# Pairwise products of 32 embeddings on one core: 7 stores a tile with rows of 7 to 30 KB instead of 21, and one buffer of turned x filled in two halves

## The chip, the cores and the metric

The kernel runs on one core of a Trainium2 chip. Times are device microseconds (us) of that core, the median of several executions. The engines are named as in the profile: PE is TensorE's matmul, PEld its weight load, DVE is VectorE, ACT is ScalarE, POOL is GpSimd, SP is SyncE, which here issues transfers only. All transfers run on 16 DMA engines.

## The reference

```python
# x: [4096, 32, 64] float32; W: [496, 64, 64] float32; PAIRS: all (i, j) with i < j, in order
v_i = x[:, PAIRS[:, 0], :]
v_j = x[:, PAIRS[:, 1], :]
proj = einsum('bpe,pfe->bpf', v_i, W)
y = proj * v_j                       # [4096, 496, 64]
```

Each of the 496 pairs of fields has its own 64 x 64 matrix; field i's vector is multiplied by it, and the product elementwise by field j's vector. The output has 520 MB, x 33.6 MB, W 8.1 MB (8.4 MB as it is laid out for the chip).

## The kernel before, in words

A tile is 128 batch rows, which lie on the 128 partitions; there are 32 tiles. The first and the last are written out, the thirty between them run in a loop whose body holds two. W is loaded once and stays: fields 2g and 2g+1 form group g, the even field's matrices in partitions 0 to 63, the odd field's in 64 to 127, so that two matmuls of 64 rows run side by side on PE.

For a tile, ACT issues the load of x into one of two row buffers (L178). PE turns the 16 groups (L206, 16 transposes of 128 x 128), ACT copies them out of PSUM into `x_turned` (L184, two copies of 8 groups), and they are the stationary operands of the matmuls. The turn for tile t+1 is made during tile t, before its step 15, so `x_turned` has two buffers.

A tile's matmuls are cut into steps (`STEPS`, 20 of them, and the step of the turn). A step has an even and an odd unit, each of up to 1024 columns, which fill one PSUM slot of two banks each. There are four slots, used as two pairs in turn: PE fills one pair (L238 the even unit, L246 the odd) while DVE empties the other. DVE multiplies a unit by x and writes it into `stage` (L283), then counts `unit_done`. The turn takes a pair of slots as a step does. `wait_for_slot` lets PE overwrite a slot when the unit of two steps back is done, or the turned x is copied.

A tile's output rows of 126,976 bytes leave in 21 stores (`STORE_FIELDS`): one for each of the fields 0 to 15, and five for the rest. A store has 128 rows, one a partition, of 3,840 to 7,936 bytes. SP issues it as soon as its last unit is done (L156). The stage has 14 slots of 7,936 bytes a partition, used in a ring; DVE waits on a slot's semaphore (`stored`) before it writes there for a later store, until that slot's last store has landed. The order on every engine is that of the program; nothing is scheduled by costs. The names [waits ...] below are these semaphores.

Of the kernel before, what the change touches and what calls it, by code (L numbers as in the profile page):

```python
# [10 lines left out]
P = 128  # L11
BATCH, FIELDS, EMBED = 4096, 32, 64
TILES = BATCH // P
# [12 lines left out]
SLOT_COLS = 2 * BANK  # L26
SLOT_PAIRS = SLOT_COLS // EMBED
STEP_PAIRS_OF_SLOTS = 2

# [9 lines left out]
def plan_steps():  # L39

    steps = []
    for g in range(8):
# [11 lines left out]
UNITS = 2 * N  # L55

TURN_BEFORE = 15
assert (N + 1) % STEP_PAIRS_OF_SLOTS == 0
# [11 lines left out]
assert 2 * STORES % STAGES == 0  # L70
STAGE_TURNS = 2 * STORES // STAGES

# [7 lines left out]
LAST_UNIT_OF_STORE = [unit_of_store(k) for k in range(STORES)]  # L80
STORES_IN_ORDER = sorted(range(STORES), key=lambda k: LAST_UNIT_OF_STORE[k])

# [14 lines left out]
def build(nc, x, wt, out):  # L97
    with ExitStack() as ctx:  # L98
# [21 lines left out]
        unit_done = sem("unit_done")  # L120
        stored = [sem(f"stored{s}") for s in range(STAGES)]

# [8 lines left out]

        def slot_pair(s):

            at = 2 * ((s + (s >= TURN_BEFORE)) % 2)
            return slots[at], slots[at + 1]

        TURN_SLOTS = [slots[2 * (TURN_BEFORE % 2)], slots[2 * (TURN_BEFORE % 2) + 1]]
        FIRST_TURN_SLOTS = [slots[2], slots[3]]

        def stage_of(k, buffer):  # L140
            return (buffer * STORES + k) % STAGES

        def stores_before(t, buffer, k):

            return (t - buffer) * (STAGE_TURNS * 8) + 16 * ((buffer * STORES + k) // STAGES)

# [3 lines left out]
        @block.sync  # L150
        def _(sp):
            def tile(t, buffer, first, last):
                for k in STORES_IN_ORDER:
                    sp.wait_ge(unit_done, t * UNITS + LAST_UNIT_OF_STORE[k] + 1)  # L154
                    a, n = STORE_START[k], STORE_COLS[k]
                    sp.dma_start(out[bass.ds(t * P, P), a:a + n], stage[:, stage_of(k, buffer), 0:n]) \  # L156
                        .then_inc(stored[stage_of(k, buffer)], 16)
# [6 lines left out]
            for s in range(STAGES):  # L164
                uses = sum(stage_of(k, b) == s for k in range(STORES) for b in range(2)) * (TILES // 2)
                sp.wait_ge(stored[s], 16 * uses)

# [7 lines left out]
        @block.scalar  # L175
        def _(act):
            def load_x(t, buffer):
                act.dma_start(x_rows[:, buffer, :], x[bass.ds(t * P, P), :]).then_inc(x_landed[buffer], 16)  # L178

            def evacuate_turned(t, buffer, from_slots):  # L180
                for half in range(2):
                    act.wait_ge(half_turned, 2 * t + half + 1)
                    a = half * GROUPS // 2
                    nc.scalar.activation(  # L184
                        x_turned[:, buffer, a:a + GROUPS // 2, :],
                        from_slots[half][:, :].rearrange("p (g b) -> p g b", b=P), COPY) \
                        .then_inc(x_turned_ready, 1)

            def tile(t, buffer, first, last):
                if not last:  # L190
                    if not first:

                        act.wait_ge(unit_done, t * UNITS)
                    load_x(t + 1, 1 - buffer)
                    evacuate_turned(t + 1, 1 - buffer, TURN_SLOTS)

            load_x(0, 0)
            evacuate_turned(0, 0, FIRST_TURN_SLOTS)
            over_tiles(act, tile)

        @block.tensor
        def _(pe):
# [7 lines left out]
            def wait_for_slot(t, s, half, first, last):  # L210

                before = s - 4 if last and s - 2 == TURN_BEFORE else s - 2
                if before == TURN_BEFORE:
                    pe.wait_ge(x_turned_ready, 2 * (t + 1) + half + 1)
                elif before >= 0:
                    p = before - (before > TURN_BEFORE)
                    pe.wait_ge(unit_done, t * UNITS + 2 * p + half + 1)
                elif not first:
                    pe.wait_ge(unit_done, (t - 1) * UNITS + 2 * (before + N) + half + 1)  # L220

            def multiply(t, buffer, p, first, last):
                s = p + (p >= TURN_BEFORE)
                even, odd = (pieces(side) for side in STEPS[p])
                even_slot, odd_slot = slot_pair(p)
                if p == 0:

                    pe.wait_ge(x_turned_ready, 2 * t + 2)
# [4 lines left out]
                for n in range(max(len(even), len(odd))):  # L233
                    if n == 0:
                        wait_for_slot(t, s, 0, first, last)
                    if n < len(even):
                        i, col, wcol, cols = even[n]
                        done = nc.tensor.matmul(even_slot[:, col:col + cols], x_turned[0:EMBED, buffer, i // 2, :],  # L238
                                                w[0:EMBED, wcol:wcol + cols], start=True, stop=True)
                        if n == len(even) - 1:  # L240
                            done.then_inc(even_multiplied, 1)
                    if n == 0:
                        wait_for_slot(t, s, 1, first, last)
                    if n < len(odd):
                        i, col, wcol, cols = odd[n]
                        done = nc.tensor.matmul(odd_slot[:, col:col + cols], x_turned[EMBED:P, buffer, i // 2, :],  # L246
                                                w[EMBED:P, wcol:wcol + cols], start=True, stop=True)
                        if n == len(odd) - 1:
                            done.then_inc(odd_multiplied, 1)

            def tile(t, buffer, first, last):
                for p in range(N):
                    if p == TURN_BEFORE and not last:
                        pe.wait_ge(x_landed[1 - buffer], x_landings(t + 1, 1 - buffer))
                        for half in range(2):
# [6 lines left out]
            for half in range(2):  # L262
                turn(0, half, FIRST_TURN_SLOTS[half])
            over_tiles(pe, tile)

        @block.vector
        def _(dve):
            def tile(t, buffer, first, last):
                dve.wait_ge(x_landed[buffer], x_landings(t, buffer))
                opened = set()  # L270
                for p in range(N):
                    for half in range(2):
                        multiplied = (even_multiplied, odd_multiplied)[half]
                        dve.wait_ge(multiplied, t * N + p + 1)  # L274
                        slot, col = slot_pair(p)[half], 0
                        for i, j, pairs in STEPS[p][half]:
                            k, n = STORE_OF_FIELD[i], pairs * EMBED
                            if k not in opened:
                                opened.add(k)
                                if not first or k >= STAGES:  # L280
                                    dve.wait_ge(stored[stage_of(k, buffer)], stores_before(t, buffer, k))  # L281
                            a = (first_pair(i) + j - i - 1) * EMBED - STORE_START[k]
                            done = nc.vector.tensor_tensor(stage[:, stage_of(k, buffer), a:a + n],  # L283
                                                           slot[:, col:col + n],
                                                           x_rows[:, buffer, j * EMBED:j * EMBED + n], MULT)
# [26 lines left out]
```

## Time and profile before

| what | value |
|---|---|
| median of 3 runs | 1370.84 us (1370.83 to 1371.69) |
| the profiled execution, its own time | 1372.38 us |
| its span, first to last instruction | 1370.3 us |
| PE, DVE, ACT busy | 92%, 87%, 5% of the span |
| DMA | 562.20 MB in 103,689 packets, mean 410 GB/s |

In the views, windows are stretches of the span in us, a DMA share is the mean busy share of the 16 engines (it can pass 1 where packets overlap), and PEclk is the granted TensorE clock, 1.00 being 2.4 GHz.

### The profile page before, as it was taken

What the parts mean: (1) busy time and instruction counts of PE and PEld (TensorE: products, weight loads), DVE (VectorE), ACT (ScalarE), POOL (GpSimd) and SP (SyncE); (2) the same over time, 40 slices, a digit from 0 to 9 for tenths busy, and PEclk for the clock granted to TensorE, in tenths of its full rate; (3) what the DMA queues carried; (4) which work ended last, traced back from release to release, by engine and by line L of the source; (5) the groups of instructions that cost most, each with busy time, mean ns of one, the idle gap of its engine ahead of it and who ended that gap; (6) DMA issues with size and microseconds to landing.
All of it is one profiled execution on the core that took longest, in us unless ns stands there. A gap on an engine that the chain in (4) does not pass through costs nothing.

```text
span 1370.3 us, 17935 instructions
## 1 busy us (share of the span) xinstructions
PE 1257.6 (92%) x5376; PEld 639.9 (47%) x5376; DVE 1185.9 (87%) x1504; ACT 63.4 (5%) x65; POOL 0.7 (0%) x6
## 2 busy tenths in 40 slices
PE   7999999999999999999999999999999999899993
PEld 3555544444444444444444444444444444445441
DVE  5999989888898888898888988888988889888893
ACT  0000000000000000000000000000000000000000
POOL 0000000000000000000000000000000000000000
PEclk9999999999999999999999999999999999999996
DMA  9999999999999999999999999999999999999996
GB/s 386 422 414 422 415 417 412 414 414 424 414 415 414 414 417 420 412 413 413 412 422 414 413 413 412 422 413 412 412 412 412 423 415 399 413 418 417 400 423 261
DMA packets 103689, 562.20 MB, mean 410 GB/s; under 512 B 11648, under 2 KB 12032, under 8 KB 99584
## 3 DMA queue, kind: packets, MB, share of 16 engines
q1 hardware_dynamic: 99072, 528.53, 94.3%
q10 hardware_dynamic: 4608, 33.56, 6.0%
q8 instruction: 5, 0.08, 0.0%
q14 instruction: 4, 0.03, 0.0%
HBM read 41.94 MB, written 520.09 MB: 410 GB/s over the span
## 4 chain that ended last, share of the span: by engine, by line
DMA 46%; SPq 25%; PE 17%; issue 5%; DVE 5%; DVEq 0%; ACT 0%
DMA out<-stage 45%; SPq L156 25%; PE slot L246 9%; PE slot L238 8%; DVE stage L283 5%; PE slot L206 1%; DMA x_rows<-x 1%; SPq L154 0%; DVEq L274 0%; ACT x_turned L184 0%; DVEq L281 0%; DVEq L98 0%; SPq L127 0%
## 5 line engine op out<-in xcount | busy, mean ns | idle before, releaser
L283 DVE TENSOR_TENSOR stage<-slot,x_rows 128x512 f32<-128x512 f32 (+15 forms) x1504 | 1185.9, 853 | 164.4 <-DMA out<-stage 78.8
L238 PE MATMUL slot<-w,x_turned 64*128 64x512 f32 (+4 forms) x2560 | 1059.4, 540 | 25.9 <-DVE stage L283 24.8
L246 PE MATMUL slot<-w,x_turned 64*128 64x512 f32 (+3 forms) x2304 | 950.3, 542 | 55.2 <-DVE stage L283 54.6
L246 PEld LDWEIGHTS slot<-w,x_turned 64*128 64x128 f32 x2304 | 391.5, 187 | 516.8 <-DVE stage L283 378.8
L238 PEld LDWEIGHTS slot<-w,x_turned 64*128 64x128 f32 x2560 | 398.1, 186 | 158.4 <-DVE stage L283 123.4
L184 ACT ACTIVATE x_turned<-slot 128x1024 f32<-128x1024 f32 x64 | 62.1, 1021 | 1232.7 <-PE slot L206 1232.7
L206 PE MATMUL slot<-identity,x_rows 128*128 128x128 f32 x512 | 64.6, 281 | 8.5 <-DMA x_rows<-x 8.5
L206 PEld LDWEIGHTS slot<-identity,x_rows 128*128 128x128 f32 x512 | 56.9, 143 | 31.9 <-DVE stage L283 22.7
L184 ACT ACT_TABLE_LOAD x1 | 1.3, 1283 | 1.2 <-PEq L305 1.2
L172 POOL TENSOR_SCALAR_AFFINE_SELECT identity<-identity 128x128 f32<-128x128 f32 x1 | 0.3, 294 | 0.2 <-POOL identity L170 0.2
L170 POOL MEMSET identity<- 128x128 f32 x1 | 0.2, 205 | 0.3 <-POOLq L305 0.3
L305 POOL MEMSET const-bfloat16-1.0<- 128x1 bf16 x1 | 0.1, 102 | 0.0
L305 POOL MEMSET const-uint8-127<- 128x1 uint8 x1 | 0.1, 102 | 0.0
L305 POOL MEMSET const-float32-0.0<- 128x1 f32 x1 | 0.1, 99 | 0.2 <-issue 0.2
L305 POOL MEMSET const-float32-1.0<- 128x1 f32 x1 | 0.1, 99 | 0.0
## 6 DMA issues: line engine op xcount, KB each, us to landing
out<-stage SPq DMA_DIRECT2D x64, 960.0 KB, 20.8
out<-stage SPq DMA_DIRECT2D x64, 928.0 KB, 20.8
out<-stage SPq DMA_DIRECT2D x64, 800.0 KB, 21.6
out<-stage SPq DMA_DIRECT2D x64, 672.0 KB, 21.6
x_rows<-x ACTq DMA_DIRECT2D x32, 1024.0 KB, 10.0
out<-stage SPq DMA_DIRECT2D x32, 992.0 KB, 19.5
out<-stage SPq DMA_DIRECT2D x32, 896.0 KB, 21.5
out<-stage SPq DMA_DIRECT2D x32, 864.0 KB, 22.2
```

The source lines that it names most:

```text
L156: sp.dma_start(out[bass.ds(t * P, P), a:a + n], stage[:, stage_of(k, buffer), 0:n]) \
L170: nc.gpsimd.memset(identity[:, :], 0.0).then_inc(identity_zeroed, 1)
L172: nc.gpsimd.affine_select(out=identity[:, :], in_=identity[:, :], compare_op=NOT_EQUAL, fill=1.0, base=0, pattern=[[-1, P]], channel_multi ...
L184: nc.scalar.activation(x_turned[:, buffer, a:a + GROUPS // 2, :], from_slots[half][:, :].rearrange("p (g b) -> p g b", b=P), COPY) \
L206: last = nc.tensor.transpose(slot[:, n * P:(n + 1) * P], x_rows[:, buffer, g * P:(g + 1) * P], identity[:, :])
L238: done = nc.tensor.matmul(even_slot[:, col:col + cols], x_turned[0:EMBED, buffer, i // 2, :], w[0:EMBED, wcol:wcol + cols], start=True, st ...
L246: done = nc.tensor.matmul(odd_slot[:, col:col + cols], x_turned[EMBED:P, buffer, i // 2, :], w[EMBED:P, wcol:wcol + cols], start=True, sto ...
L283: done = nc.vector.tensor_tensor(stage[:, stage_of(k, buffer), a:a + n], slot[:, col:col + n], x_rows[:, buffer, j * EMBED:j * EMBED + n], ...
L305: nc = bacc.Bacc("TRN2", target_bir_lowering=False, num_devices=1)
```

## The change

A tile's output leaves in 7 stores: fields 0-3, 4-7, 8-11, 12-15, 16-19, 20-23 and 24-30, with rows of 30,208, 26,112, 22,016, 17,920, 13,824, 9,728 and 7,168 bytes. Each store has its own place in the stage; only the seventh shares one, with the third (place 2). The stage holds 119,808 bytes a partition where the ring held 111,104. The same place is used for the same fields in every tile.

`x_turned` has one buffer. Its second half (groups 8 to 15, first used in step 16) is turned before step 6 of the same tile; the first half of the next tile's is turned before step 18, when the steps that read it (0 to 15) are over. Each of the two turns takes one slot, and its step in the order of slots. The last steps are cut otherwise: fields 22 and 23 alone, then 24 to 27, then 28 to 30, so a tile has 22 steps. The load of x stands where it stood.

```diff
-TURN_BEFORE = 15
+TURN_SECOND_BEFORE = 6
+TURN_NEXT_BEFORE = 18
-    for evens, odds in (((16,), (17,)), ((18,), (19,)), ((20,), (21,)), ((22, 24), (23, 25)),
-                        ((26, 28, 30), (27, 29))):
+    for evens, odds in (((16,), (17,)), ((18,), (19,)), ((20,), (21,)), ((22,), (23,)), ((24, 26), (25, 27)),
+                        ((28, 30), (29,))):
...
-STORE_FIELDS = [(i,) for i in range(16)] + [(16, 17), (18, 19), (20, 21), (22, 23, 24, 25), (26, 27, 28, 29, 30)]
+STORE_FIELDS = [range(0, 4), range(4, 8), range(8, 12), range(12, 16), range(16, 20), range(20, 24), range(24, 31)]
+STORE_PLACE = [0, 1, 2, 3, 4, 5, 2]
-STAGE_COLS = max(STORE_COLS)
-STAGES = 14
+PLACE_COLS = [max(n for n, q in zip(STORE_COLS, STORE_PLACE) if q == place) for place in range(PLACES)]
...
-        x_turned = sbuf("x_turned", [P, 2, GROUPS, P])
-        stage = sbuf("stage", [P, STAGES, STAGE_COLS])
+        x_turned = sbuf("x_turned", [P, GROUPS, P])
+        stage = sbuf("stage", [P, sum(PLACE_COLS)])
...
+        def step_of(p):
+
+            return p + (p >= TURN_SECOND_BEFORE) + (p >= TURN_NEXT_BEFORE)
+
+        def slots_of(s):
+
+            return slots[2 * (s % 2)], slots[2 * (s % 2) + 1]
...
-                before = s - 4 if last and s - 2 == TURN_BEFORE else s - 2
-                if before == TURN_BEFORE:
-                    pe.wait_ge(x_turned_ready, 2 * (t + 1) + half + 1)
+                before = s - 2
+                if before == SECOND_STEP and half or before == NEXT_STEP and (half or last):
+                    before -= 2
+                if before == SECOND_STEP:
+                    pe.wait_ge(x_turned_ready, 2 * t + 2)
+                elif before == NEXT_STEP:
+                    pe.wait_ge(x_turned_ready, 2 * t + 3)
...
             def tile(t, buffer, first, last):
                 for p in range(N):
-                    if p == TURN_BEFORE and not last:
+                    if p == TURN_SECOND_BEFORE:
+                        wait_for_slot(t, SECOND_STEP, 0, first, last)
+                        turn(buffer, 1, slots_of(SECOND_STEP)[0])
+                    if p == TURN_NEXT_BEFORE and not last:
                         pe.wait_ge(x_landed[1 - buffer], x_landings(t + 1, 1 - buffer))
-                        for half in range(2):
-                            wait_for_slot(t, TURN_BEFORE, half, first, last)
-                            turn(1 - buffer, half, TURN_SLOTS[half])
+                        wait_for_slot(t, NEXT_STEP, 0, first, last)
+                        turn(1 - buffer, 0, slots_of(NEXT_STEP)[0])
                     multiply(t, buffer, p, first, last)
```

On PE, in the first tile before the change, both halves of the turn stand between step 14 and step 15 (the 512 and 64 columns into slot0):

```order
L238 MATMUL slot0<-w,x_turned 128x512 [waits unit_done,w_landed7]
L246 MATMUL slot1<-w,x_turned 128x512 [waits unit_done]
L206 MATMUL slot2<-identity,x_rows 128x128 [waits unit_done,x_landed1]
L206 MATMUL slot2<-identity,x_rows 128x128 x7
L206 MATMUL slot3<-identity,x_rows 128x128 [waits unit_done]
L206 MATMUL slot3<-identity,x_rows 128x128 x7
L238 MATMUL slot0<-w,x_turned 128x512 [waits unit_done]
L246 MATMUL slot1<-w,x_turned 128x512 [waits unit_done]
L238 MATMUL slot0<-w,x_turned 128x64
```

Of the change, the turn ahead of step 6, from the end of step 5 (slot2, slot3) to the start of step 7 (slot0):

```order
L248 MATMUL slot2<-w,x_turned 128x192
L256 MATMUL slot3<-w,x_turned 128x128
L211 MATMUL slot0<-identity,x_rows 128x128 [waits unit_done]
L211 MATMUL slot0<-identity,x_rows 128x128 x7
L248 MATMUL slot2<-w,x_turned 128x512 [waits unit_done,w_landed3]
L256 MATMUL slot3<-w,x_turned 128x512 [waits unit_done]
L248 MATMUL slot2<-w,x_turned 128x512
L256 MATMUL slot3<-w,x_turned 128x512
L248 MATMUL slot0<-w,x_turned 128x512 [waits x_turned_ready]
```

One run of 16 transposes that took two slots became a run of 8 that takes one, and another such run of 8 stands ahead of step 18. The step behind a turn goes into the same pair of slots as the step ahead of it.

On DVE, the end of the loop body's first tile and the start of the next, before the change (the steps of fields 22 to 25 and of 26 to 30, then step 0):

```order
L283 TENSOR_TENSOR stage<-slot0,x_rows 128x576 [waits stored12,even_multiplied]
L283 TENSOR_TENSOR stage<-slot0,x_rows 128x448
L283 TENSOR_TENSOR stage<-slot1,x_rows 128x512 [waits odd_multiplied]
L283 TENSOR_TENSOR stage<-slot1,x_rows 128x384
...
L283 TENSOR_TENSOR stage<-slot2,x_rows 128x320 [waits stored13,even_multiplied]
L283 TENSOR_TENSOR stage<-slot2,x_rows 128x192
L283 TENSOR_TENSOR stage<-slot2,x_rows 128x64
L283 TENSOR_TENSOR stage<-slot3,x_rows 128x256 [waits odd_multiplied]
L283 TENSOR_TENSOR stage<-slot3,x_rows 128x128
...
L283 TENSOR_TENSOR stage<-slot0,x_rows 128x1024 [waits stored0]
```

The same place of the change (fields 22 and 23, 24 to 27, 28 to 30, then step 0):

```order
L294 TENSOR_TENSOR stage<-slot3,x_rows 128x512 [waits odd_multiplied]
...
L294 TENSOR_TENSOR stage<-slot0,x_rows 128x448 [waits stored2]
L294 TENSOR_TENSOR stage<-slot0,x_rows 128x320
L294 TENSOR_TENSOR stage<-slot1,x_rows 128x384 [waits odd_multiplied]
L294 TENSOR_TENSOR stage<-slot1,x_rows 128x256
...
L294 TENSOR_TENSOR stage<-slot2,x_rows 128x192 [waits even_multiplied]
L294 TENSOR_TENSOR stage<-slot2,x_rows 128x64
L294 TENSOR_TENSOR stage<-slot3,x_rows 128x128 [waits odd_multiplied]
...
L294 TENSOR_TENSOR stage<-slot0,x_rows 128x1024 [waits stored0]
```

DVE has 7 waits on `stored` a tile where it had 21. The one ahead of the 448 columns of field 24 is for the third store of the same tile; the other six are for stores of the tile before. The last step ahead of step 0 has 384 columns where it had 960.

## Rows read from the trace of the kernel before

**Rows 1.** The page: span, busy time, 40 slices, DMA packets.
```profile
span 1370.3 us, 17935 instructions
...
PE 1257.6 (92%) x5376; PEld 639.9 (47%) x5376; DVE 1185.9 (87%) x1504; ACT 63.4 (5%) x65; POOL 0.7 (0%) x6
...
DMA  9999999999999999999999999999999999999996
...
DMA packets 103689, 562.20 MB, mean 410 GB/s; under 512 B 11648, under 2 KB 12032, under 8 KB 99584
```

**Rows 2.** Turned x copied by ACT, in order of time: start, length, idle before.
```profile
42.75 1.94 ACT L184 ACTIVATE x_turned<-slot 128x1024 f32<-128x1024 f32 x2 [29.58 <-PE slot L206]
81.92 1.94 ACT L184 ACTIVATE x_turned<-slot 128x1024 f32<-128x1024 f32 x2 [37.23 <-PE slot L206]
...
242.63 1.94 ACT L184 ACTIVATE x_turned<-slot 128x1024 f32<-128x1024 f32 x2 [40.06 <-PE slot L206]
...
1124.80 1.94 ACT L184 ACTIVATE x_turned<-slot 128x1024 f32<-128x1024 f32 x2 [40.05 <-PE slot L206]
```

**Rows 3.** Windows: length, busy by engine, then PEclk, DMA share, GB/s.
```profile
692.00:706.00 14.00, 13.99 (x59) 7.38 (x58) 12.37 (x17) 1.32 (x2) 0.00 (x0) 1.00 1.02 426
...
712.00:722.00 10.00, 9.04 (x45) 4.73 (x44) 8.90 (x16) 0.00 (x0) 0.00 (x0) 1.00 1.02 416
...
722.00:730.00 8.00, 7.39 (x31) 3.35 (x31) 7.88 (x8) 0.00 (x0) 0.00 (x0) 1.00 1.01 380
```

**Rows 4.** DMA packets of the first two of these windows.
```profile
DMA packets 970, 5.96 MB, mean 426 GB/s; under 512 B 107, under 2 KB 107, under 8 KB 970
...
DMA packets 938, 4.16 MB, mean 416 GB/s; under 512 B 101, under 2 KB 101, under 8 KB 938
```

**Rows 5.** Windows of the tail, columns as in rows 3.
```profile
1354.00:1356.00 2.00, 0.00 (x0) 0.00 (x0) 0.00 (x0) 0.00 (x0) 0.00 (x0) 0.50 1.02 419
...
1360.00:1366.00 6.00, 0.00 (x0) 0.00 (x0) 0.00 (x0) 0.00 (x0) 0.00 (x0) 0.50 0.06 26
...
1366.01:1368.31 2.30, 0.00 (x0) 0.00 (x0) 0.00 (x0) 0.00 (x0) 0.00 (x0) 0.50 0.06 27
1368.31:1369.48 1.18, 0.00 (x0) 0.00 (x0) 0.00 (x0) 0.00 (x0) 0.00 (x0) 0.50 0.06 26
1368.31:1369.48 1.17, 0.00 (x0) 0.00 (x0) 0.00 (x0) 0.00 (x0) 0.00 (x0) 0.50 0.06 26
```

**Rows 6.** DMA packets of the windows of 2.30 and 1.18 us: packets, MB, share.
```profile
q1 hardware_dynamic: 9, 0.06, 6.3%
...
q1 hardware_dynamic: 9, 0.03, 6.4%
```

**Rows 7.** DMA issues of the page: count, KB each, us to landing.
```profile
out<-stage SPq DMA_DIRECT2D x64, 960.0 KB, 20.8
...
out<-stage SPq DMA_DIRECT2D x32, 480.0 KB, 19.6
```

**Rows 8.** DVE in order of time in the first tile, and at the end.
```profile
16.88 16.99 DVE L283 TENSOR_TENSOR stage<-slot,x_rows 128x1024 f32<-128x1024 f32 x18 [16.88 <-PE slot L238]
...
44.84 1.36 DVE L283 TENSOR_TENSOR stage<-slot,x_rows 128x576 f32<-128x576 f32 x2 [1.48 <-PE slot L238]
...
1346.58 3.67 DVE L283 TENSOR_TENSOR stage<-slot,x_rows 128x576 f32<-128x576 f32 x9 [0.37 <-PE slot L238]
```

**Rows 9.** The turn on PE in the first tile.
```profile
41.62 1.97 PE L206 MATMUL slot<-identity,x_rows 128*128 128x128 f32 x16
```

**Rows 10.** Who waited for whom: us in total, times, longest.
```profile
DVE stage L283 <- DMA out<-stage: 78.8, 104, 1.8
DVE stage L283 <- PE slot L238: 77.6, 102, 16.9
```

**Rows 11.** SP's stores (L156): duration ns min/median/max, times, then issue to landing.
```profile
L156 SPq DMA_DIRECT2D out<-stage x672: 332/1427/5965, 20.3 to 1350.8; - x168
...
DMA to landing us min/median/max: 10.6/21.5/26.3
```

More of the change, by code:

```diff
@@ L42, in plan_steps @@
     steps = []
-    for g in range(8):
+    for g in range(GROUPS // 2):
         cut = 16 if pairs_of(2 * g + 1) >= 24 else 8
@@ L67 @@
 STORE_OF_FIELD = {i: k for k, f in enumerate(STORE_FIELDS) for i in f}
-STAGE_COLS = max(STORE_COLS)
-STAGES = 14
-assert 2 * STORES % STAGES == 0
-STAGE_TURNS = 2 * STORES // STAGES
+PLACES = max(STORE_PLACE) + 1
+PLACE_COLS = [max(n for n, q in zip(STORE_COLS, STORE_PLACE) if q == place) for place in range(PLACES)]
+PLACE_START = [sum(PLACE_COLS[:place]) for place in range(PLACES)]
+STORES_AT = [STORE_PLACE.count(place) for place in range(PLACES)]
 def unit_of_store(k):
@@ L120, in build @@
         unit_done = sem("unit_done")
-        stored = [sem(f"stored{s}") for s in range(STAGES)]
+        stored = [sem(f"stored{place}") for place in range(PLACES)]
         block = ctx.enter_context(nc.Block())
@@ L130, in over_tiles, with stage_of, stores_before @@
             tile(TILES - 1, 1, False, True)
[L132 to L145, printed above, removed]
+        def step_of(p):
+            return p + (p >= TURN_SECOND_BEFORE) + (p >= TURN_NEXT_BEFORE)
+        def slots_of(s):
+            return slots[2 * (s % 2)], slots[2 * (s % 2) + 1]
+        SECOND_STEP = TURN_SECOND_BEFORE
+        NEXT_STEP = TURN_NEXT_BEFORE + 1
+        FIRST_TURN_SLOT = slots[2]
+        def stage_of(k):
+            a = PLACE_START[STORE_PLACE[k]]
+            return stage[:, a:a + STORE_COLS[k]]
+        def stores_before(t, k):
+            place = STORE_PLACE[k]
+            return t * (16 * STORES_AT[place]) + 16 * STORE_PLACE[:k].count(place)
         def x_landings(t, buffer):
@@ L152, in tile @@
             def tile(t, buffer, first, last):
-                for k in STORES_IN_ORDER:
+                for k in range(STORES):
                     sp.wait_ge(unit_done, t * UNITS + LAST_UNIT_OF_STORE[k] + 1)
                     a, n = STORE_START[k], STORE_COLS[k]
-                    sp.dma_start(out[bass.ds(t * P, P), a:a + n], stage[:, stage_of(k, buffer), 0:n]) \
-                        .then_inc(stored[stage_of(k, buffer)], 16)
+                    sp.dma_start(out[bass.ds(t * P, P), a:a + n], stage_of(k)).then_inc(stored[STORE_PLACE[k]], 16)
             for g in range(GROUPS):
@@ L162, in _ @@
             over_tiles(sp, tile)
-            for s in range(STAGES):
-                uses = sum(stage_of(k, b) == s for k in range(STORES) for b in range(2)) * (TILES // 2)
-                sp.wait_ge(stored[s], 16 * uses)
+            for place in range(PLACES):
+                sp.wait_ge(stored[place], 16 * STORES_AT[place] * TILES)
         @block.gpsimd
@@ L178, in load_x, with evacuate_turned @@
                 act.dma_start(x_rows[:, buffer, :], x[bass.ds(t * P, P), :]).then_inc(x_landed[buffer], 16)
-            def evacuate_turned(t, buffer, from_slots):
-                for half in range(2):
[L182 to L187, printed above, removed]
+            def evacuate_turned(count, half, slot):
+                act.wait_ge(half_turned, count)
+                a = half * GROUPS // 2
+                nc.scalar.activation(x_turned[:, a:a + GROUPS // 2, :],
+                                     slot[:, :].rearrange("p (g b) -> p g b", b=P), COPY).then_inc(x_turned_ready, 1)
             def tile(t, buffer, first, last):
@@ L194, in tile @@
                     load_x(t + 1, 1 - buffer)
-                    evacuate_turned(t + 1, 1 - buffer, TURN_SLOTS)
+                evacuate_turned(2 * t + 2, 1, slots_of(SECOND_STEP)[0])
+                if not last:
+                    evacuate_turned(2 * t + 3, 0, slots_of(NEXT_STEP)[0])
             load_x(0, 0)
-            evacuate_turned(0, 0, FIRST_TURN_SLOTS)
+            evacuate_turned(1, 0, FIRST_TURN_SLOT)
             over_tiles(act, tile)
@@ L261, in _ @@
             pe.wait_ge(x_landed[0], x_landings(0, 0))
-            for half in range(2):
-                turn(0, half, FIRST_TURN_SLOTS[half])
+            turn(0, 0, FIRST_TURN_SLOT)
             over_tiles(pe, tile)
@@ L279, in tile @@
                                 opened.add(k)
-                                if not first or k >= STAGES:
-                                    dve.wait_ge(stored[stage_of(k, buffer)], stores_before(t, buffer, k))
+                                if not first or STORE_PLACE[k] in STORE_PLACE[:k]:
+                                    dve.wait_ge(stored[STORE_PLACE[k]], stores_before(t, k))
                             a = (first_pair(i) + j - i - 1) * EMBED - STORE_START[k]
-                            done = nc.vector.tensor_tensor(stage[:, stage_of(k, buffer), a:a + n],
-                                                           slot[:, col:col + n],
+                            done = nc.vector.tensor_tensor(stage_of(k)[:, a:a + n], slot[:, col:col + n],
                                                            x_rows[:, buffer, j * EMBED:j * EMBED + n], MULT)
```

21 lines of the change are left out of this document (10 added, 11 removed).

## The prediction

> **What bounds the kernel now.** I read the page first, then when tiles follow each other, then the transfers inside a tile. The page shows PE at 92%, DVE at 87% and the DMA engines at 9 tenths or more in all slices but the last [rows 1], so three resources look full, and the shares don't tell which of them sets the pace. The times at which ACT copies the turned x tell it, since that happens once a tile: the first two copies stand 81.92 - 42.75 = 39.17 us apart, later 21 tiles take 1124.80 - 242.63 = 882.2 us, 42.01 us each [rows 2]. 39.17 us is what PE and DVE need when nothing else holds them. The 2.8 us on top come once the ring of stage slots has filled, from the stores: DVE waits for landings 104 times, 78.8 us in all, and an issue on SP, which takes 0.33 us at its shortest, takes 1.43 us in the median, because transfers queue for about 21.5 us [rows 10, 11]. The DMA engines are the bound.
>
> What do they spend their time on? Three windows of one tile answer [rows 3]. All have a DMA share above 1, so the engines never stop for lack of work. With large rows they move 426 GB/s, with small rows 416, and in the 8 us in which the next x begins to arrive 380. By the packet counts [rows 4] the large rows have on average 5.96 MB / 863 = 6,906 bytes, the small ones 4.16 MB / 837 = 4,970.
>
> The price of a row can be read in the tail. From 1360 us on the share is 0.06, one of sixteen, at 26 to 27 GB/s: a single engine still works, on its queue of rows, while the other 15 have ended between 1356 and 1360 [rows 5]. In it a window of 2.30 us holds exactly eight rows and a mark [rows 6]; they are those of a 960 KB store, 7,680 bytes each [rows 7]. The next window, with eight rows of 3,840 bytes and a mark, is 1.17 us long if it closes as the mark starts and 1.18 if behind it. The difference, 1.12 to 1.13 us for 30,720 bytes, is 0.0365 to 0.0368 ns a byte; what is left, twice the short window less the long one over nine packets, is 4.4 to 6.7 ns a packet whatever its size. I take 0.0367 and 5. Against the large-row window this gives (863 x (253.5 + 5) + 107 x 5) / 16 = 13.98 us of 14.00. For the small rows it gives 9.84 us of 10.00: 0.16 us is unexplained. The x window loses 8 x (1 - 380/425) = 0.85 us. Summed for a mean engine: 562.20 MB / 16 x 0.0367 = 1289.5 us, 103,689 / 16 x 5 = 32.4, 32 x 0.85 = 27, 32 x 0.16 = 5; together 1354, against an end of most engines near 1357. The last engine ends some 12 us later and sets the end.
>
> **The change, part by part.** *Fewer packets.* Fourteen stores less a tile are 14 x 128 x 32 / 16 = 3,584 rows and 14 x 32 = 448 marks less on each engine, 4,032 packets at 5 ns: **20.2 us** (17.7 at 4.4 ns, 27.0 at 6.7). The bytes stay. This lies on the path as long as the late engine always has work.
>
> The Trainium skill, page "DMA: Bandwidth & Descriptors", section "Why small descriptors are slow (HBM only)", charges about 3 bus cycles for a packet beside one for each 32 bytes. With the 0.0367 ns a byte of rows 5 a cycle would be 1.17 ns, so by that page (an estimate) a packet costs 3.5 ns and the change gives 14.2 us, 1354 us; the trace has a little more, and the sum goes by the trace.
>
> *The slow small rows.* The 0.16 us a tile stands at rows of 4 to 5 KB, and rows of 6.9 KB are free of it. The new rows are all of 7 KB or more, so between 0 and 5 us go; I take 2.5, since the row shows where it is but not why.
>
> *The late engine.* It falls 12 us behind in 32 tiles. In the tail its rows move at 27 GB/s, one sixteenth of 426, so rows don't show what delays it. If it is paid by the store, two thirds go, 8.5 us; if by the byte, nothing. I take nothing.
>
> *The load of x* keeps place and size: its 0.85 us a tile stays.
>
> *The wait that is added.* The third and seventh store share a place, so DVE, ahead of field 24, waits for the third store of the same tile; behind it in DVE's queue stand the last two steps and all of the next tile, and PE with both pairs of slots full. When that store lands, the late engine still has the fourth to sixth, 8 x 41,472 bytes or 12.2 us, then the seventh, 2.1 us once DVE has written it, and the next x, 2.4 + 0.85: 17.5 us. Until the next tile's first store can be issued DVE needs 1,792 columns, 2.3 us at the 3.67 us for 2,880 of the last units, and 118 pairs, 7,552 columns, 8.5 us at the 16.99 us for the first 15,104 [rows 8], with a pause of about 0.6 between: 11.4 us. Some 6 us are left for the issue (0.33 [rows 11]) and the first byte, so the engine doesn't run dry: cost 0. The shortest of the seven margins is this one; at all other places DVE may run at least 44% of a tile ahead.
>
> *Turn in two halves, other last steps.* These lengthen the chain of PE and DVE, not the path, while DMA is slower. The turn of 16 takes 1.97 us on PE [rows 9] and costs DVE a stall of 1.48 us [rows 8]. The two new ones are half as long, but the step behind each again needs the slots of the step ahead of it. The last step before step 0 covers with 384 columns, about 0.5 us, where it had 960. These three stalls are between 0 and 1.48 us each; I take 1.2, 0.9 and 0.6, as half a turn is gone and the step's own matmuls stay. The chain becomes 39.17 - 1.48 + 2.7 = 40.4 us a tile. DMA's pace becomes 42.01 - 22.7 / 32 = 41.3. So 0.9 us of cover is left; with all three at 1.48 the chain would need 42.1 and take the lead, and the gain would be nearly gone (about 1369 us).
>
> *Start and end.* The first store can be issued 8.5 us after DVE starts at 16.88 [rows 8], at 25.4 us. W and two loads of x, 10.5 MB at 410 to 426 GB/s, keep the engines to about 27 us, so nothing is lost. At the end DVE is done at 1350.25, 19 us ahead of the transfers [rows 5, 8]; they still set the end.
>
> The sum: 20.2 + 2.5 = 22.7 us off the profiled span of 1370.3 makes 1347.6. That execution took 1372.38, its own time becomes 1349.7; the median of the runs, 1370.84, becomes **1348.1 us**.
>
> **The rivals.** *The late engine is paid by the store:* 1348 - 8.5 = 1339.5. For it: its delay is no matter of its rows' speed. Against it: nothing shows that it goes with stores.
>
> *Long rows are cut.* No row of more than 8 KB stands among the stores, so the trace doesn't exclude that the engines cut them. Cut at 8 KB, a partition's seven rows become 4 + 4 + 3 + 3 + 2 + 2 + 1 = 19 pieces, where there were 21: 512 + 448 packets less, 4.8 us, 1366.
>
> *Nothing changes:* the pace is set by bytes alone, and the 10 GB/s between the windows has another cause that stays: 1370. Against it stands the tail, where one engine shows the price of a packet without company.
>
> *Slower: the single buffer puts ACT's copy on the path.* If the step behind a turn waited not only for the turn but for the copy of 0.97 us (1.94 for two [rows 2]), each turn would cost 1.48 + 0.97, and the chain 39.17 - 1.48 + 2 x 2.45 + 0.6 = 43.2 us; 16.9 + 32 x 43.2 + 5 us for the last store is 1404. It decides against the change from a chain of (1370.8 - 21.9) / 32 = 42.15 us. Against it: the slot that the copy frees is filled again one step later, and the half that is turned is read ten steps later, or in the next tile. The Trainium skill, page "Trainium Kernel Development and Optimization", section "Best Practices", advises double buffers to overlap transfers with work, and speaks against a single `x_turned` in general; no row here shows a copy that was waited for in a full tile.
>
> **How the numbers follow.** The forecast, 1343 to 1356 by the bounds of the packet's price and of the small rows, has 0.60. The late engine's gain has 0.14, cut rows 0.09, nothing 0.07, slower 0.10. The range 1337 to 1366 takes in the first three. A measurement of this kernel tells about 0.2% from no change, 2.7 us. Faster by more: 0.60 + 0.14 + 0.09 = 0.83; same 0.07; slower 0.10.
>
> **What would show it.** Packets fall to 562.2 MB in about 39,200, with 4,480 under 512 bytes. Windows ahead of the x load move 428 to 434 GB/s, without the stretch at 416. Tiles follow each other every 41.3 us. DVE waits on `stored` only ahead of field 24, near 0.9 us a tile, and SP's issues take 0.3 to 0.5 us. Wrong would be: a DMA share well below 1 in a middle tile (a place comes free too late, or the chain leads), tiles of 42 us or more, packets of 8 KB in number, or windows that stay at 416 to 426.

## The result, and the profile after

The changed kernel takes 1347.53 us (median of 4 runs, 1347.44 to 1347.57), the kernel before 1371.07 (4 runs): a ratio of 0.9826 (95% interval 0.9814 to 0.9837), 23.5 us less. The span fell from 1370.3 to 1345.7 us, 24.6 less.

The page of the changed kernel first: busy time by engine, the packets, the first and the last store among the DMA issues (KB each, us to landing).

```profile
span 1345.7 us, 16145 instructions
...
PE 1252.3 (93%) x5504; PEld 665.6 (49%) x5504; DVE 1181.2 (88%) x1504; ACT 66.8 (5%) x65; POOL 0.7 (0%) x6
...
DMA packets 39177, 562.18 MB, mean 418 GB/s; under 512 B 4480, under 2 KB 4864, under 8 KB 10496
...
out<-stage SPq DMA_DIRECT2D x32, 3776.0 KB, 14.6
...
out<-stage SPq DMA_DIRECT2D x32, 896.0 KB, 14.7
```

The bytes are the same, the packets 64,512 fewer than in [rows 1]. Long rows leave whole: cut rows would show as more packets under or at 8 KB, and the count is the one of whole rows. PE and DVE do about the same work in a shorter span.

The changed kernel's pace, by ACT's copies in order of time (start, length). A tile has two; these are the ones 20 us behind the other.

```profile
88.44 1.02 ACT L189 ACTIVATE x_turned<-slot 128x1024 f32<-128x1024 f32 x1 [20.14 <-PE slot L211]
...
129.06 1.02 ACT L189 ACTIVATE x_turned<-slot 128x1024 f32<-128x1024 f32 x1 [20.14 <-PE slot L211]
...
253.22 1.02 ACT L189 ACTIVATE x_turned<-slot 128x1024 f32<-128x1024 f32 x1 [20.14 <-PE slot L211]
...
1286.02 1.02 ACT L189 ACTIVATE x_turned<-slot 128x1024 f32<-128x1024 f32 x1 [20.14 <-PE slot L211]
```

An early tile takes 129.06 - 88.44 = 40.62 us, where it took 39.17 in [rows 2]: the chain of PE and DVE is longer. From 253.22 on 25 tiles take 41.31 us each, where they took 42.01. Between floor and pace lay 2.8 us; now it is 0.7.

Windows of the changed kernel: ahead of an x load, in the first 8 us of one, and a long stretch (columns as in [rows 3]).

```profile
690.00:717.00 27.00, 25.63 (x117) 13.83 (x115) 24.24 (x36) 1.02 (x1) 0.00 (x0) 1.00 0.99 425
718.00:726.00 8.00, 7.98 (x34) 3.26 (x33) 8.00 (x9) 0.00 (x0) 0.00 (x0) 1.00 0.99 390
...
300.00:1280.00 980.00, 927.27 (x4082) 492.03 (x4079) 876.66 (x1118) 48.09 (x47) 0.00 (x0) 0.99 1.00 419
```

The same long stretch of the kernel before:

```profile
300.00:1280.00 980.00, 913.95 (x3906) 462.83 (x3902) 863.64 (x1091) 44.57 (x46) 0.00 (x0) 1.00 1.01 414
```

The stretch at 416 GB/s is gone; the pause with the x load (390) is still there, and by the prediction's reading it is 8 x (1 - 390/425) = 0.66 us, where it was 0.85.

DVE of the changed kernel around a tile's end, in order of time (start, length, idle before and what ended it):

```profile
710.37 2.88 DVE L294 TENSOR_TENSOR stage<-slot,x_rows 128x704 f32<-128x704 f32 x4 [1.23 <-PE slot L248]
713.71 2.41 DVE L294 TENSOR_TENSOR stage<-slot,x_rows 128x448 f32<-128x448 f32 x7 [0.45 <-DMA out<-stage]
716.90 12.27 DVE L294 TENSOR_TENSOR stage<-slot,x_rows 128x1024 f32<-128x1024 f32 x12 [0.78 <-PE slot L248]
730.51 4.81 DVE L294 TENSOR_TENSOR stage<-slot,x_rows 128x1024 f32<-128x1024 f32 x6 [1.34 <-PE slot L248]
```

Three stalls come from the chain: 1.34 us behind the turn ahead of step 6, 1.23 behind the one ahead of step 18, 0.78 at the start of the next tile. The 448 columns of field 24 are the only place in a tile that waits for a landing.

Who waited for whom in the changed kernel (us, times, longest):

```profile
DVE stage L294 <- PE slot L248: 129.9, 130, 15.7
...
DVE stage L294 <- DMA out<-stage: 17.6, 24, 1.3
...
PE slot L248 <- ACT x_turned L189: 1.1, 1, 1.1
```

SP's stores (duration ns min/median/max) and their time to landing:

```profile
L164 SPq DMA_DIRECT2D out<-stage x224: 332/332/353, 24.2 to 1335.0; - x112
...
DMA to landing us min/median/max: 10.1/14.4/16.7
```

Against [rows 10, 11], DVE's waits for landings fell from 78.8 to 17.6 us, and those for PE rose from 77.6 to 129.9. An issue takes its shortest time throughout, and a store lands after 14.4 us instead of 21.5. The 24 waits, 0.73 us each, are the distance from floor to pace: 25 x 0.69 = 17.3 us. PE waited once in the whole run for a copy of turned x.

Each of these waits is for one engine. By the semaphore records, fifteen engines had landed their share of the third store at 709.69 to 710.03, the last one at 713.69, and DVE starts field 24 at 713.71. In the median of the tiles the last engine lands its share of this store 4.1 us after the fifteenth; in the kernel before it was some 7 us for any store.

The end of the changed kernel, in windows (columns as in [rows 3]):

```profile
1339.70:1341.70 2.00, 0.00 (x0) 0.00 (x0) 0.00 (x0) 0.00 (x0) 0.00 (x0) 0.50 0.97 402
...
1342.75:1344.42 1.67, 0.00 (x0) 0.00 (x0) 0.00 (x0) 0.00 (x0) 0.00 (x0) 0.50 0.12 52
```

All sixteen engines work until about 1342.5. Fourteen end by 1342.74, and two (a share of 0.12, an eighth) go on to 1344.4 and 1344.7. In [rows 5] fifteen had ended near 1357, and one worked 12 us longer.

### The profile page after: what moved, and what is told of

Its sections match the earlier page's. It is cut to its first block and busy times, and to the rows that moved or that the text cites. A ratio compares the mean times of both kernels' runs of the same rounds, so it can differ in the third digit from the quotient of the medians.

```text
span 1345.7 us, 16145 instructions
## 1 busy us (share of the span) xinstructions
PE 1252.3 (93%) x5504; PEld 665.6 (49%) x5504; DVE 1181.2 (88%) x1504; ACT 66.8 (5%) x65; POOL 0.7 (0%) x6
## 2 busy tenths in 40 slices
DMA packets 39177, 562.18 MB, mean 418 GB/s; under 512 B 4480, under 2 KB 4864, under 8 KB 10496
## 5 line engine op out<-in xcount | busy, mean ns | idle before, releaser
L294 DVE TENSOR_TENSOR stage<-slot,x_rows 128x512 f32<-128x512 f32 (+15 forms) x1504 | 1181.2, 855 | 153.8 <-PE slot L248 129.9
L248 PE MATMUL slot<-w,x_turned 64*128 64x512 f32 (+5 forms) x2624 | 1046.7, 529 | 71.4 <-DVE stage L294 70.3
L256 PEld LDWEIGHTS slot<-w,x_turned 64*128 64x128 f32 x2368 | 395.5, 187 | 404.9 <-DVE stage L294 253.0
L248 PEld LDWEIGHTS slot<-w,x_turned 64*128 64x128 f32 x2624 | 421.2, 186 | 239.6 <-DVE stage L294 214.7
L189 ACT ACTIVATE x_turned<-slot 128x1024 f32<-128x1024 f32 x64 | 65.5, 1023 | 1239.2 <-PE slot L211 1239.2
L211 PE MATMUL slot<-identity,x_rows 128*128 128x128 f32 x512 | 70.8, 282 | 8.7 <-DMA x_rows<-x 8.7
```

Source lines behind the costliest of these rows:

```text
L189: nc.scalar.activation(x_turned[:, a:a + GROUPS // 2, :], slot[:, :].rearrange("p (g b) -> p g b", b=P), COPY).then_inc(x_turned_ready, 1)
L211: last = nc.tensor.transpose(slot[:, n * P:(n + 1) * P], x_rows[:, buffer, g * P:(g + 1) * P], identity[:, :])
L294: done = nc.vector.tensor_tensor(stage_of(k)[:, a:a + n], slot[:, col:col + n], x_rows[:, buffer, j * EMBED:j * EMBED + n], MULT)
```

## The experiments

My theory: packets cost each engine about 5 ns apiece, and their number alone makes the gain. A store always has 128 rows, so the runs change rows and stores together and don't tell a price by the row from one by the store. The rivals: the fixed places or the turn in halves make it, or the late engine does, which is paid by the store. In the table, a ratio is to the kernel before on the same chip (1371.45 to 1371.51 us; 1371.07 for the change); us a tile is read from ACT's copies as above, GB/s from the window 300 to 1280.

| kernel | packets | us | ratio (95%) | us a tile | GB/s |
|---|---|---|---|---|---|
| before | 103,689 | 1371.5 | 1 | 42.01 | 414 |
| e3: the turn alone | 103,690 | 1373.70 | 1.0014 (1.0005 to 1.0024) | 42.07 | 413 |
| e1: the change, rows of before | 103,689 | 1373.89 | 1.0016 (1.0006 to 1.0025) | 42.15 | 411 |
| e4: before with 14 stores | 71,433 | 1358.60 | 0.9910 (0.9893 to 0.9926) | 41.68 | 415 |
| e2: the change, each store halved | 71,433 | 1358.70 | 0.9905 (0.9888 to 0.9921) | 41.64 | 415 |
| the change | 39,177 | 1347.53 | 0.9826 (0.9814 to 0.9837) | 41.31 | 419 |

**e1, the change with its stores cut into rows like those of before.** Each place is emptied by up to four stores, 21 a tile in all; only the last two are divided otherwise than before (fields 22 and 23, then 24 to 30):

```diff
-                    sp.dma_start(out[bass.ds(t * P, P), a:a + n], stage_of(k)).then_inc(stored[STORE_PLACE[k]], 16)
+                    for c, n in CUTS[k]:
+                        a = STORE_START[k] + c
+                        sp.dma_start(out[bass.ds(t * P, P), a:a + n], stage_of(k)[:, c:c + n]) \
+                            .then_inc(stored[STORE_PLACE[k]], 16)
```

> The changed kernel with its seven places and two half turns, but each place's rows leave in the pieces of before, 21 stores a tile, issued together when the place is full. My theory, that the gain is the price of packets on the DMA engines' path: 4,032 packets more on each engine at 5 ns give 20 us back, and up to 5 us more if rows of 4 to 5 KB are slow in themselves: 1367.5 to 1373 us, tiles of about 42.0 us, windows of small rows at 416 GB/s again. Rival, that the places or the turn made the gain: about 1347.5 us, unchanged.

With the old number of rows the whole gain is gone, in the new places and with the new turn: neither makes it. The time is 0.9 us above the range expected.

**e2, two halves by column for each store.** The loop of e1 with other cuts:

```diff
+CUTS = [[(0, n // 2), (n // 2, n // 2)] for n in STORE_COLS]
```

> The changed kernel with each of the seven stores cut in two halves by columns, 14 stores a tile. Packet theory: 1,792 rows and 224 marks more on each engine at 5 ns, 10 us, so 1357.5 us, half way between the two kernels. Rival, that a long row is cut inside the chip anyway and only the count of stores matters through the marks and issues: 1 to 2 us more than 1347.5. Rival, that places or turn made the gain: 1347.5.

1358.70 stands between e1 and the change, as the packet count does.

**e3, the turn and the 22 steps alone,** with the ring and the 21 stores of before:

```diff
-STORE_FIELDS = [range(0, 4), range(4, 8), range(8, 12), range(12, 16), range(16, 20), range(20, 24), range(24, 31)]
-STORE_PLACE = [0, 1, 2, 3, 4, 5, 2]
+STORE_FIELDS = [(i,) for i in range(16)] + [(16, 17), (18, 19), (20, 21), (22, 23, 24, 25), (26, 27, 28, 29, 30)]
```

> The kernel before with the other part of the change alone: one buffer of turned x, turned in two halves, 22 steps, but 21 stores in the ring of 14 slots. Packet theory: the engines' pace of 42.0 us a tile stays and the chain of PE and DVE, 40.4 us, lies below it: 1370.8 us within 1.5. Rival, that the turn is part of the gain: clearly below 1368. Rival, that the longer chain costs: above 1373.

Alone it gives nothing, and perhaps costs some 2 us: 1373.70 is above the 1373 that the expectation named as the sign of a cost. The interval excludes no change by little, and the difference is less than the 0.2% named in the prediction. e1 is as much above before, and e2 is level with e4: at 14 stores the turn and the places together cost nothing that can be measured.

**e4, the kernel before with two fields a store,** without fixed places and with the old turn; its ring has seven slots of twice the size:

```diff
-STORE_FIELDS = [(i,) for i in range(16)] + [(16, 17), (18, 19), (20, 21), (22, 23, 24, 25), (26, 27, 28, 29, 30)]
+STORE_FIELDS = [(i, i + 1) for i in range(0, 26, 2)] + [(26, 27, 28, 29, 30)]
-STAGES = 14
+STAGES = 7
```

> The kernel before with stores of two fields each, 14 a tile with rows of 3.3 to 15.6 KB, in a ring of 7 larger slots of the same total size; the turn is that of before. Packet theory: 1,792 rows and 224 marks less on each engine, 10 us, and 1 to 4 us of the slow small rows: 1357 to 1361 us. Rival, that the gain needs the fixed places or the new turn: 1371. Rival, that fewer and larger slots stall DVE: slower than 1371.

12.9 us less from fewer stores in the kernel before, without the rest of the change. A step of seven stores a tile is 2,016 packets an engine: before to e4 gives 6.4 ns for each, e1 to e2 7.5, e2 to the change 5.5. The first step is dearer by 2 to 4 us, which is where the small rows' 0.16 us a tile would be.

These kernels tell about the late engine, too. Their ends, in windows (columns as in [rows 3]); e1:

```profile
1354.20:1369.20 15.00, 5.22 (x31) 4.03 (x29) 5.39 (x11) 0.00 (x0) 0.00 (x0) 0.64 1.02 412
1369.20:1372.20 3.00, 0.00 (x0) 0.00 (x0) 0.00 (x0) 0.00 (x0) 0.00 (x0) 0.50 0.07 29
```

e3:

```profile
1354.10:1358.10 4.00, 0.00 (x0) 0.00 (x0) 0.00 (x0) 0.00 (x0) 0.00 (x0) 0.50 1.00 410
1358.10:1364.10 6.00, 0.00 (x0) 0.00 (x0) 0.00 (x0) 0.00 (x0) 0.00 (x0) 0.50 0.14 57
1364.10:1372.10 8.00, 0.00 (x0) 0.00 (x0) 0.00 (x0) 0.00 (x0) 0.00 (x0) 0.50 0.06 23
```

Both have 21 stores and take the same time. In e3, with the ring, two engines work on behind 1358 and then one alone from 1364 to 1371.3; in e1, with the fixed places, two work on for 1.5 us. So the lag at the end isn't paid by the store, and to shorten it gains nothing by itself: in e1 the other fourteen end later (1369 instead of 1358), and the last ones at 1371.0 (in e3 at 1371.3).

**e5 and e6, the transfers alone,** with 7 and with 21 stores, SP issuing one behind the other from one piece of the stage:

```diff
             def tile(t):
                 for k in range(STORES):
                     a, n = STORE_START[k], STORE_COLS[k]
+                    sp.dma_start(out[bass.ds(t * P, P), a:a + n], stage[:, 0:n]).then_inc(stored[k], 16)
```

> The transfers alone: W, two loads of x and the 32 tiles' stores in 7 pieces, from a zeroed region, with no matmul, no turn, no multiply and no wait between stores. By the price read in the tail, 528.5 MB / 16 at 0.0367 ns a byte are 1212 us, 2,160 packets at 5 ns 11, start and end 3: about 1226 us, and about 12 us more if one engine is late by the byte (its lag at the end is then about 12 us again).

> The same transfers alone with the 21 stores of before; matmul, turn and multiply are left out. Packet theory: 4,032 packets more on each engine, 20 us more than with 7 stores (17.7 to 27); if rows of 4 to 5 KB are slow in themselves 25. Rival, that the compute engines make the price (their traffic beside the rows, or DVE's waits): no or much less difference, under 10 us. If the late engine is paid by the store, its lag at the end is three times that with 7 stores; if by the byte, the same.

e5 takes 1244.51 us (ratio 0.9074, 0.9059 to 0.9089), e6 1283.91 (0.9363, 0.9347 to 0.9378). A middle window of e5 (length, DVE, POOL, PEclk, DMA share, GB/s):

```profile
400.00:500.00 100.00, 0.00 (x0) 0.00 (x0) 1.00 1.01 428
```

and of e6:

```profile
400.00:500.00 100.00, 0.00 (x0) 0.00 (x0) 1.00 1.02 414
```

The sign is as expected, the size isn't: 39.4 us over 4,032 packets are 9.8 ns each, twice the price that I read in the tail and over the upper end of 27 us. e5 itself takes 18 us more than the 1226 expected without a late engine. The packet records show that all rows last a little longer here: one of 7,680 bytes 295 ns in e6 in the median and 291 in the kernel before, one of 3,840 bytes 152 and 149. And no engine is late; the last window of e6 is empty where the one before it is nearly full:

```profile
1278.00:1281.00 3.00, 0.00 (x0) 0.00 (x0) 1.00 0.93 378
1281.00:1282.00 1.00, 0.00 (x0) 0.00 (x0) 1.00 0.01 4
```

So bytes alone or stores alone make no engine late.

**e7, the seventh store shares place 3 with the fourth** instead of place 2 with the third: a shorter wait for a place, by one store.

```diff
-STORE_PLACE = [0, 1, 2, 3, 4, 5, 2]
+STORE_PLACE = [0, 1, 2, 3, 4, 5, 3]
```

> The changed kernel with the seventh store sharing the fourth store's place instead of the third's. My margin: when the fourth store lands the late engine has 6.9 + 2.1 + 3.25 = 12.3 us of work queued, and DVE, issue and first byte need 11.4 + 0.3 + about 1.5 = 13.2 until the next tile's first rows: the engine runs dry about 0.9 us a tile, 1376 us (1360 to 1385), with long waits of DVE ahead of field 24. Rival, that the shared place is no constraint: 1347.5.

It takes 1416.78 us (1.0332, 1.0315 to 1.0350), 69 more than the change: the mechanism was right, the size too small. DVE of e7, in order of time:

```profile
711.33 2.41 DVE L294 TENSOR_TENSOR stage<-slot,x_rows 128x448 f32<-128x448 f32 x7 [1.95 <-DMA out<-stage]
```

its waits (us, times, longest):

```profile
PE slot L248 <- DVE stage L294: 117.0, 95, 5.2
DVE stage L294 <- DMA out<-stage: 68.1, 32, 4.7
```

and its windows (columns as in [rows 3]):

```profile
711.00:716.00 5.00, 3.59 (x10) 1.82 (x12) 3.56 (x8) 0.00 (x0) 0.00 (x0) 0.79 0.98 412
...
713.93:717.34 3.41, 3.41 (x11) 1.78 (x9) 2.23 (x2) 0.00 (x0) 0.00 (x0) 0.50 1.04 395
...
723.00:726.00 3.00, 3.00 (x18) 1.64 (x16) 3.00 (x4) 0.00 (x0) 0.00 (x0) 1.00 0.38 161
...
723.10:725.00 1.90, 1.90 (x10) 0.78 (x8) 1.90 (x3) 0.00 (x0) 0.00 (x0) 1.00 0.00 0
```

At the tile's end all engines run dry, from 723.1 to 725.0. Field 24 may start at 711.33, and SP issues the next tile's first store at 724.18: 12.85 us. In the packet records its first row starts at 725.01, 0.83 us behind the issue. Once the fourth store has landed an engine has 17.5 us less that store's 5.3 (8 x 17,920 bytes at 0.0367 ns) left, 12.2, against 12.85 + 0.83 = 13.7: an estimate of 1.5 us dry. The records show 1.9, and 25 tiles take 43.27 us each, 2.0 more than the change's.

**e8, x loaded for the first two tiles only;** the later tiles use these two again.

```diff
-                if not last:
-                    if not first:
-                        act.wait_ge(unit_done, t * UNITS)
-                    load_x(t + 1, 1 - buffer)
+                if first:
+                    load_x(1, 1)
```

> The changed kernel with x loaded for the first two tiles alone and used again by the others, so 30 loads are left out. The engines' pace falls by the 2.4 us of the load and its 0.85 us of pause to 38.0 us a tile, below the chain of PE and DVE, which then sets the pace: tiles of 40.6 us, as in the first tiles of the changed kernel, and 1320 to 1328 us. Rival, that transfers were not the limit in the changed kernel but the chain: 1345 to 1348 us.

1327.07 us (0.9676, 0.9660 to 0.9692). DVE waits for no landing. Its chain of waits, by engine, is PE and DVE nearly all the way, where the change's chain breaks off at the end of its transfers:

```profile
PE 50%; DVE 34%; issue 14%; DMA 1%; DVEq 0%; ACT 0%
```

A long window (columns as in [rows 3]) has engines with time to spare:

```profile
300.00:1280.00 980.00, 939.18 (x4153) 496.54 (x4150) 890.36 (x1133) 49.12 (x48) 0.00 (x0) 1.00 0.94 400
```

Its tiles take 40.62 us, 25 of them: this is the floor of PE and DVE. In the change transfers are the limit still, by 0.7 us a tile.

**e9, e5 with the x loads,** one a tile, each behind the tile before's last store, and the stores one tile apart:

```diff
+                    if not first:
+                        sp.wait_ge(stored[k], 16 * t)
```

> The transfers alone with 7 stores a tile, as before, and the load of one x a tile beside them, begun when the last store of the tile before has landed; matmul, turn and multiply are left out. If the load of x alone makes the pause and delays the one engine: 30 loads more at 2.4 + 0.85 us on the 1244.5 us without them, 1342 us, and an engine that falls behind by some 10 us. Rival, that the compute engines make pause and lag: 1317 us and landings of the 16 engines within 1 us.

1325.66 us (0.9674, 0.9656 to 0.9692). This is between the two expectations. 30 loads more than e5 cost 81.2 us, 2.7 each; a load's own 1,024 KB take 2.4, so 0.3 are left for a pause, about half of the change's 0.66. The rest goes with the computing kernel; what in it makes the difference isn't shown. And here engines drift apart; the end of e9 in windows (length, DVE, POOL, PEclk, DMA share, GB/s):

```profile
1310.90:1314.90 4.00, 0.00 (x0) 0.00 (x0) 1.00 0.99 421
1314.90:1322.90 8.00, 0.00 (x0) 0.00 (x0) 1.00 0.41 172
```

They end over 8 us, but step by step and not one behind fifteen as in [rows 5]. Loads of x beside stores spread the engines; that they make the one late engine isn't shown.

**e10, the x loads issued by SP,** in the queue of the stores:

```diff
+                if not first and not last:
+                    sp.wait_ge(unit_done, t * UNITS)
+                    sp.dma_start(x_rows[:, 1 - buffer, :], x[bass.ds((t + 1) * P, P), :]) \
+                        .then_inc(x_landed[1 - buffer], 16)
```

> The changed kernel with the loads of x (but the first two) issued by SP between the stores of two tiles instead of by ACT, so that they stand in the stores' own queue. If the pause of 0.85 us a tile belongs to the start of a read beside writes, it stays: 1347.5 us within 2. If it comes from two queues sharing the engines, it goes, and the late engine's lag with it: down to the chain's 1327 us.

1348.67 us (0.9835, 0.9819 to 0.9852). The pause is there with one queue, in a window of e10 (columns as in [rows 3]) behind the load's issue at 717.84:

```profile
722.00:726.00 4.00, 3.99 (x17) 1.68 (x16) 4.00 (x5) 0.00 (x0) 0.00 (x0) 1.00 1.01 362
```

It isn't made by two queues that alternate.

**e11, x in two loads of half a row,** the second ten steps later:

```diff
+                    act.wait_ge(unit_done, t * UNITS + 20)
+                    load_x(t + 1, 1 - buffer, 1)
```

> The changed kernel with each x loaded in two transfers of half rows, the second when ten of the tile's steps are done. If the pause is paid by the start of a load: 30 times 0.85 us more, about 1373 us. If it is paid by the byte: only 8 rows and a mark more an engine and tile at 5 ns, 1349 us.

1372.02 us (1.0006, 0.9995 to 1.0017), but PE waited for the second half (us, times, longest):

```profile
PE slot L218 <- DMA x_rows<-x: 47.9, 16, 11.6
```

A wait of its own is mixed in, so this tells nothing about whether a pause is paid by the load.

## Why the prediction was right

**Fewer packets.** Right, and the term that matters: 20.2 us at 5 ns, measured 5.5 to 7.5 ns a step. From e1, which differs from the change by its stores alone, it is 26.4 us with the small rows, 6.5 ns a packet; from the change's 23.5 us, with all its parts, 5.8. The tail of the kernel before also says to what the price belongs: in its packet records rows of 7,680 bytes start every 287.0 ns and rows of 3,840 every 145.9, and the mark behind them takes 6. That is 2 x 145.9 - 287.0 = 4.8 ns for each row beside its bytes, so there the price is one of the row and not of the store. At 4.8 and 6 ns the fewer packets give 19.9 us; what the kernel gains beyond that isn't attributed.

The Trainium skill, page "DMA: Bandwidth & Descriptors", section "Why small descriptors are slow (HBM only)", gave 14.2 us (an estimate) by its three cycles for a packet, less than the runs. This section of the Trainium skill also names 32 bytes of metadata for each operation, which I had left out; at 0.0367 ns a byte both together are 4.7 ns (an estimate), and the tail's 4.8 agrees.

**The slow small rows.** I took half of 5 us. The 416 GB/s stretch is gone, but the times don't tell how much that gave: 22.7 lies nearer to the medians' 23.5, 20.2 + 5 = 25.2 nearer to the span's 24.6, and the profiled execution of the kernel before was 1.3 us above its median. The dearer first step (by 2 to 4 us) agrees in size; that small rows are its cause was only argued.

**The late engine.** Nothing was right as a price, since the last engine still sets the end and gained about what the packets and the small rows give. What I said of it, that it falls 12 us behind, doesn't stay: in the middle of the run it is some 4 us behind the fifteen others, and at the end two engines are 2 us behind. But it still sets the pace, since the waits at field 24 are for it. The others gained only 14.5 us (from about 1357 to 1342.5), less than their packets' 20.2: with the fixed places they wait for the last one, as in e1; the long window's 414 to 419 GB/s (1.2%, where the pace gained 1.7%) says the same. The rival "paid by the store" falls with e1 against e3, and with e5 and e6. Why one engine is late in this kernel isn't settled.

**The load of x** kept its pause: 390 GB/s where there were 380, or 0.66 us where I took 0.85 for both kernels.

**The wait that is added** is at field 24 alone, as forecast, 0.73 us where DVE waits against a forecast 0.9. That it cost nothing of its own isn't shown: no run has seven places. I had 17.5 - 11.4 = 6.1 us for the issue and the first byte. Field 24 starts at 713.71 and the next store is issued at 725.56, 11.85 us; with the 0.83 of e7 behind it some 4.8 us are left. But this is the margin of the late engine, for which I had worked it out. In the packet records the fifteen others start the next tile's first row at 726.8 to 727.4, as soon as 1.2 us behind the issue, so they have about 0.4 us left, and only the late one starts it at 730.6. e7 takes 5.3 us of cover away, and costs 69 us.

**Turn and last steps.** The stalls were to be 1.2, 0.9 and 0.6 and are 1.34, 1.23 and 0.78; the chain was to be 40.4 us and is 40.6 (e8). That is so near because two errors balance. With the stalls as measured my sum gives 41.0, but it left out that two more stalls of the old order go, 0.31 and 0.37 us in each tile of the kernel before:

```profile
85.68 5.48 DVE L283 TENSOR_TENSOR stage<-slot,x_rows 128x960 f32<-128x960 f32 x6 [0.31 <-PE slot L238]
91.53 20.67 DVE L283 TENSOR_TENSOR stage<-slot,x_rows 128x576 f32<-128x576 f32 x27 [0.37 <-PE slot L238]
```

DMA's pace was to be 41.3 and is 41.31. Cover of 0.9 us is 0.7.

**The rivals.** Cut rows fall with the packet count, "nothing" with the result, and ACT's copy on the path with a chain of 40.6 us instead of 43.2 and a single wait of PE for a copy. The Trainium skill, page "Trainium Kernel Development and Optimization", section "Best Practices", advises double buffers to overlap transfers with compute. `x_turned` is filled by ACT's copies and not by a transfer, and one buffer of it costs nothing measurable at 14 stores (e2 against e4) and some 2 us at most at 21 (e3).

**What was to be seen.** The windows ahead of x were to reach 428 to 434 GB/s and have 425 to 427: there the engines, all but the last, have nothing to do for moments (share 0.99), since DVE waits for the last one. By the prediction's own words, windows that stay at 416 to 426 were a sign of being wrong, and the 425 from 690 to 717 is such a window, though the gain came.

**The sum.** 1348.1 against 1347.53 came out nearer than its terms did. Packets and small rows, taken at 22.7 us, gave 23.5 to 26.4, and the turn and the places, put at nothing, may have cost some 2 us (e1 and e3 against before): that these cancel is luck. The range 1343 to 1356 isn't what the named bounds give either: 17.7 + 0 and 27.0 + 5 us off 1370.8 are 1353 and 1339. The result lies in both.

## What to carry to other kernels

Where the DMA engines are the bound, at rows of 4 to 8 KB too, count packets and price them in the kernel's own tail: 64,512 packets less on 16 engines were worth 1.7% here, without a byte less. When buffers are made fewer and larger, work out for each place what is still queued when it comes free, against what the next store needs until its first byte; one place later made a difference of 69 us. And a straggling engine's lag at the end is no reserve: ask whether the last engine itself has less to do.

## What the runs showed of the hardware that I had not expected

- A packet costs 9.8 ns where 16 engines stream stores alone (e6 less e5), but 5.5 to 7.5 ns in the computing kernel and 4.4 to 6.7 in its tail. The records put it into the rows, which last some 4 ns longer in e6; why they do is open.
- In the computing kernel one engine lands its share of each store after the fifteen others: some 7 us in the middle of the kernel before and 4 in the change. At the end it is 8 to 10 us behind the next with the ring of 14 slots (e3, before), 3 us with the ring of seven (e4), and two engines are 2 us behind with the fixed places; with stores alone all end within 0.5 us (e6). With x loads and no computing the engines end over 8 us, step by step.
- The start of an x load slows the engines to 362 to 390 GB/s for 4 to 8 us beside computing, in one queue or two; without computing a load costs 0.3 us beyond its bytes (e9).
- In e7 PE stood idle for 2.5 us up to 712.41, and the granted clock of TensorE was 0.50 from 713.93 to 717.34, 1.2 GHz instead of 2.4; it is 1.00 in the change's window from 690 to 717. DVE's way from field 24 to the next store was 1.0 us longer in e7 (12.85 against 11.85), and 0.8 of it are waits for PE in this stretch (1.11 + 0.26 + 0.23 us against 0.78). So a wait for a landing can cost more than itself.
